# A state-space scan on Trainium2: the product with C taken for two states in one GpSimd instruction

## What was changed

GpSimd no longer multiplies one state by C with an instruction of 128 x 1024 elements, but two neighbouring states with one of 128 x 2048. `prod` holds three pairs of products instead of three single ones. The sum on TensorE runs four steps behind the scan instead of two, and so does VectorE's move of `py`. GpSimd scales its diagonals two pairs ahead of the pair that it multiplies, four to five steps, instead of two steps; both diagonals of a pair are made before a product.

```diff
--- before.py
+++ after.py
@@ -770,8 +770,9 @@
     TILES = TOKENS // T
     GROUP = 4
     CGROUPS = D_STATE // GROUP
-    NDA, NDXB, NDB, NP_ = 3, 3, 2, 3
-    AHEAD, LAG = 2, 2
+    NDA, NDXB, NDB = 3, 3, 2
+    TOGETHER, GROUPS_KEPT = 2, 3
+    AHEAD, LAG = 2, 4
     SUBS_ACT = 3
     STEPS = TILES * D_STATE
     SKIP = 2
@@ -790,7 +791,7 @@
         da = m.sb("s_da", [P, NDA, HALVES, T])
         h = m.sb("s_h", [P, D_STATE, HALVES, T])
         cb = m.sb("s_cb", [P, D_STATE, T])
-        prod = m.sb("s_prod", [P, NP_, HALVES, T])
+        prod = m.sb("s_prod", [P, GROUPS_KEPT, TOGETHER, HALVES, T])
         yt = m.sb("s_yt", [P, SUBS, D_INNER])
         yb = m.sb("s_yb", [P, SUBS, D_INNER])
         db = m.ps("s_db", [P, NDB, HALVES, BANK])
@@ -988,7 +989,7 @@
 
             def multiplied(e, i):
 
-                e.wait_ge(S["prod"], i + 1)
+                e.wait_ge(S["prod"], i // TOGETHER + 1)
 
             def c_loaded(e, g, q):
                 loads = g + 1 if q == CGROUPS - 1 else g
@@ -1080,7 +1081,7 @@
                             for half in range(HALVES):
                                 out = py[:, j // 2, (j % 2) * D_INNER + half * P:(j % 2) * D_INNER + (half + 1) * P]
                                 first = n == 0 and half == 0 and j % 2 == 0
-                                last = e.matmul(out, prod[:, i % NP_, half, j * P:(j + 1) * P], const["eye"][:, :], start=first,
+                                last = e.matmul(out, prod[:, i // TOGETHER % GROUPS_KEPT, i % TOGETHER, half, j * P:(j + 1) * P], const["eye"][:, :], start=first,
                                                 stop=(n == D_STATE - 1), is_transpose=True, skip_group_check=True)
                         last.then_inc(S["summed"], 1)
                         if n == 0 and k == SKIP:
@@ -1184,19 +1185,25 @@
                                                    ALU.mult, ALU.mult)
                         last.then_inc(S["scaled_pool"], 1)
 
-                    for i in range(AHEAD):
-                        scale(i)
-                    for i in range(STEPS):
-                        g, n = divmod(i, D_STATE)
-                        if i + AHEAD < STEPS:
-                            scale(i + AHEAD)
+                    def product(p):
+                        g, n = divmod(TOGETHER * p, D_STATE)
+                        states = slice(n, n + TOGETHER)
                         if n % GROUP == 0:
                             c_loaded(e, g, n // GROUP)
-                        e.wait_ge(S["h"], i + 1)
-                        if i >= NP_:
-                            e.wait_ge(S["summed"], i - NP_ + 1)
-                        e.tensor_tensor(prod[:, i % NP_], h[:, n], cb[:, n, :].unsqueeze(1).to_broadcast([P, HALVES, T]),
+                        e.wait_ge(S["h"], TOGETHER * (p + 1))
+                        if p >= GROUPS_KEPT:
+                            e.wait_ge(S["summed"], TOGETHER * (p - GROUPS_KEPT + 1))
+                        e.tensor_tensor(prod[:, p % GROUPS_KEPT], h[:, states],
+                                        cb[:, states, :].unsqueeze(2).to_broadcast([P, TOGETHER, HALVES, T]),
                                         ALU.mult).then_inc(S["prod"], 1)
+
+                    for i in range(2 * TOGETHER):
+                        scale(i)
+                    for p in range(STEPS // TOGETHER):
+                        for i in range(TOGETHER * (p + 2), TOGETHER * (p + 3)):
+                            if i < STEPS:
+                                scale(i)
+                        product(p)
             end_block(nc, sems)
 
         for k in range(DIRECTIONS):
```

## The program it belongs to

```python
def selective_scan(xs, dts, As, Bs, Cs, Ds, dt_bias):
    delta = softplus(dts + dt_bias)
    def step(h, inp):
        d_t, x_t, B_t, C_t = inp
        dA = exp(d_t[..., None] * As)
        h = dA * h + (d_t * x_t)[..., None] * B_t[:, :, None, :]
        y = einsum('bkdn,bkn->bkd', h, C_t)      # sum over the 16 states
        return h, y
    ...
    return ys + Ds[None, :, :, None] * xs
```

## Where the time went without the edit

| | |
|---|---|
| median of 3 runs | 27252.67 us (27248.71 to 27273.89) |
| span of the profiled execution | 27255.4 us |
| VectorE (DVE) busy | 25541.9 us, 94% |
| TensorE (PE) busy | 24154.8 us, 89% |
| ScalarE (ACT) busy | 23950.4 us, 88% |
| GpSimd (POOL) busy | 22732.5 us, 83% |

### Profiler output for the unedited kernel

How to read it: one execution, slowest core, us unless ns; L and a number is a source line. 1 busy time by engine, 2 the same in 40 slices (tenths; PEclk the granted TensorE clock), 3 DMA queues, 4 the chain that set the end, 5 groups by cost and what they waited for, 6 DMA issues and landing times. The chain is left out here.

```text
span 27255.4 us, 517756 instructions
## 1 busy us (share of the span) xinstructions
PE 24154.8 (89%) x189836; PEld 20228.8 (74%) x189836; DVE 25541.9 (94%) x25237; ACT 23950.4 (88%) x47871; POOL 22732.5 (83%) x17291
## 2 busy tenths in 40 slices
PE   3998789999999989999999888888888888888889
PEld 1776457777777777777777777777777777777777
DVE  7999999999999999999999999999999999999996
ACT  2777459999999999999999999999999999999996
POOL 0000029999999999999999999999999999999996
PEclk7999899999999999999999999999999999999999
DMA  4112333333333344444444434344444444444435
GB/s 162 51 52 75 94 102 134 134 133 135 133 134 132 134 143 148 144 147 144 147 145 146 141 140 142 141 141 142 142 141 140 145 148 144 148 146 145 148 136 199
DMA packets 1529381, 3677.49 MB, mean 135 GB/s; under 512 B 105908, under 2 KB 1156952, under 8 KB 1247192
## 3 DMA queue, kind: packets, MB, share of 16 engines
q1 hardware_dynamic: 1526872, 3644.42, 38.3%
HBM read 3055.75 MB, written 588.25 MB: 134 GB/s over the span
## 5 line engine op out<-in xcount | busy, mean ns | idle before, releaser
L1198 POOL TENSOR_TENSOR s_prod<-s_h,s_cb 128x1024 f32<-128x1024 f32 x8192 | 19555.5, 2387 | 537.3 <-DVE s_h L1166 384.6
L1166 DVE TENSOR_TENSOR_SCAN s_h<-s_da,s_h,s_db 128x512 f32<-128x512 f32 x16256 | 19365.7, 1259 | 534.5 <-PE s_db L1070 497.4
L1127 ACT ACTIVATE s_da<-s_delta,a_neg 128x512 f32<-128x512 f32 x16384 | 10856.6, 712 | 1100.6 <-DVE s_h L1166 1100.4
L1116 ACT ACTIVATE s_dxb<-s_dx,s_btok 128x256 f32<-128x256 f32 x24576 | 10621.5, 498 | 53.1 <-PEq L57 53.1
L1067 PE MATMUL s_db<-eye,s_dxb 128*128 128x128 f32 x49152 | 8273.2, 277 | 2195.0 <-issue 1419.1
L1067 PEld LDWEIGHTS s_db<-eye,s_dxb 128*128 128x128 f32 x49152 | 5605.3, 142 | 4356.4 <-issue 3152.6
L1083 PE MATMUL s_py<-eye,s_prod 128*128 128x128 f32 x65536 | 8494.6, 273 | 10.2 <-POOL s_prod L1198 9.7
L1083 PEld LDWEIGHTS s_py<-eye,s_prod 128*128 128x128 f32 x65536 | 7432.8, 142 | 13.0 <-POOL s_prod L1198 13.0
L1070 PE MATMUL s_db<-s_bdiag,s_dx 128*128 128x128 f32 x32768 | 6338.9, 275 | 0.0
L1070 PEld LDWEIGHTS s_db<-s_bdiag,s_dx 128*128 128x128 f32 x32768 | 4951.9, 191 | 0.0
L1183 POOL TENSOR_SCALAR s_bdiag<-eye,s_btok 128x128 f32<-128x128 f32 x8192 | 3172.1, 387 | 226.9 <-POOLq L57 226.9
(11 more groups left out here) (132 smaller groups left out, 16852.9 us busy)
## 6 DMA issues: line engine op xcount, KB each, us to landing
s_cb<-c_rows SPq DMA_DIRECT2D x2048, 1024.0 KB, 4.7
s_xt<-xc_tok SPq DMA_DIRECT2D x1024, 256.0 KB, 5.3
y<-s_yt SPq DMA_DIRECT2D x1024, 256.0 KB
s_yb<-y SPq DMA_DIRECT2D x768, 256.0 KB, 4.5
xc_own<-s_xc SPq DMA_DIRECT2D x256, 512.0 KB, 3.4
s_xc<-xc_own SPq DMA_DIRECT2D x256, 512.0 KB, 5.6
xc_tok<-c_ot SPq DMA_DIRECT2D x32, 2048.0 KB, 8.5
o_y<-y SPq DMA_DIRECT2D x64, 1024.0 KB, 6.2
```

The costliest lines, as they stand in the source:

```text
L1116: last = e.activation(dxb[:, i % NDXB, j, :], dx[:, g % 2, j, :], ACT.Copy, scale=btok[:, g % 2, j, n:n + 1])
L1127: last = e.activation(da[:, i % NDA, half, :], delta[:, g % 2, half, :], ACT.Exp, scale=wts[k]["a_neg"][:, half, n:n + 1])
L1166: last = e.tensor_tensor_scan(h[:, n, half, flow], da[:, i % NDA, half, flow], db[:, i % NDB, half, flow], first, ALU.mult, ALU.add)
L1198: e.tensor_tensor(prod[:, i % NP_], h[:, n], cb[:, n, :].unsqueeze(1).to_broadcast([P, HALVES, T]), ALU.mult).then_inc(S["prod"], 1)
```

## Forecast, written ahead of the run

GpSimd was taken as nearest to the bound, also holding VectorE up. A tile goes from 45.1 us (41.4 + 1.5 + 2.2) to about 43.3; 1.8 us x 512 = 920 us saved gives 26,330 us, range 26,000 to 26,780.

## On the chip

The kernel now needs 1.8% less time.

The changed kernel takes 26753.3 us (median of 4 runs, 26752.2 to 26755.4) against 27253.2 us. The ratio is 0.9816, with a 95% interval of 0.9802 to 0.983: 500 us less. The forecast of 26,330 us had the direction right, and its range of 26,000 to 26,780 us held the time only just; the gain is a little more than half of the 920 us that were forecast. It is far outside the scatter of a kernel's runs (at most 25 us here for the kernel before), but under 2%. With 2% as the bound between "same" and "faster" the outcome is "same", to which the forecast gave 0.05.

A forecast was written before the change was run, and what follows sets the result against it.

The forecast's parts named there:

- some friction: Among GpSimd, VectorE and TensorE or ScalarE: three engines all near 41.5 us a tile, counted within the 43.3 us after.
- the diagonal queued behind a product: GpSimd's queue in the scans: the scaled diagonal waits behind a product, partly causing VectorE's 2.2 us a tile.
- the wait for the scan's input: VectorE in the scans: 98.7 us in 2000, 2.2 us a tile; part should vanish with diagonals made four states ahead.
- the wait for the sums: VectorE in the scans: 67.4 us in 2000, 1.5 us a tile, from GpSimd's late last product; should vanish.
- The 45.1 us: Time of one 512-token tile before: 16 states of 2.82 us, from 284 GpSimd instructions in 400 us; 512 tiles.
- The shorter instruction: GpSimd's product of 2048 elements: 4.60 us instead of 4.77 a pair, 1.4 us a tile less, GpSimd to 41.8 us.
- The waits that were to stay: VectorE behind TensorE's preparing matmuls: about 1 us a tile remains, within the 43.3 us after.
- the other side through starving in bursts: Products starting after their second state starve TensorE and VectorE; half a microsecond more a tile, about 27,510 us; slower 0.07.

## Review

### Why the prediction was right in direction and gave too much

The forecast was a sum over a tile of 512 tokens: 45.1 us before, made of VectorE's 41.4 us of work and two waits of VectorE, 1.5 us for the sums and 2.2 us for the scan's input; 43.3 us after, with 41.4 us of work, about 1 us of waits behind TensorE's matmuls for the next tile, and some friction; 1.8 us saved, times 512 tiles. Measured were 44.1 and 43.1 us on the mean of the four directions, and 500 us in all.

**The main cause of the gain is the earlier scaling of the diagonals.** Of the diff's three parts, that one alone, put into the kernel before, took it from 27273.9 to 26823.7 us: 450 us, where the whole change gives 500 (520 against that same median). In the kernel before, TensorE often stood idle before a turning (in which it brings a step's scaled input into PSUM), and 315 of 317 such idle times in 2000 us of direction 1 ended 0.1 us after GpSimd had finished a diagonal, which had stood in its queue behind a product of 2.4 us. The tight ring GpSimd, TensorE, VectorE, GpSimd cost GpSimd, which set the pace, 0.75 us of idleness in each tile of direction 1. Two pairs ahead, the diagonals lie ready. The changed kernel with its diagonals only one pair ahead took 29034.4 us. By the Trainium skill's Perfetto Trace Analysis, "Optimization Strategy", one looks for the gaps on the engine one is optimizing for and asks how what it waits for can start sooner. The trace agrees: with the earlier scaling the gap of 0.75 us is gone from GpSimd in direction 1, and its tile went from 43.8 to 42.9 us; the remaining 0.2 us is busy time (43.05 to 42.87 us a tile). The forecast named this cause, the diagonal queued behind a product, but only as a part of the wait for the scan's input, beside the wait for the sums, which it expected to go altogether. That its direction came out right rests on this part.

**The tile was taken from the least typical direction: this is the largest error of the sum.** The 45.1 us and the 3.7 us of waits were read in direction 3 and multiplied by all 512 tiles. Directions 1, 2 and 4 had 43.8, 43.8 and 43.7 us before. The mean start was 1.0 us lower than forecast, some 500 us in all, and the mean end, 43.1 us, only 0.2 lower. In direction 1 VectorE had waits of 27.8 us for the sums and 25.8 us for its input in 2000 us, 1.2 us a tile, beside 42.5 us of work (1942 of 2000 us): 1.8 us could not come from these waits. Directions 1, 2 and 4 gave between 0.9 and 1.0 us, direction 3 gave 1.3. Direction 3 differs by 16 more matmuls a tile on TensorE, which add the input times D to `py` and take 1.95 us; no other direction has them.

**The wait for the sums did not vanish.** The prediction said that VectorE's 1.5 us a tile came from GpSimd's late product and would go with a sum four steps behind. It is 1.65 us in direction 3 after the change (76.0 us in 46 waits), so this term, put at nothing, is why direction 3 ended at 43.8 and not at 43.3 us. Its cause before the change may have been named rightly: with the diagonals early and the sum still two steps behind, the wait was 15.9 us in 2000, and that for the scan's input 100.6. Four steps behind they are 76.0 and 37.5. The later sum brought the wait back with another cause, TensorE's own order: at four steps behind, the tile's last sum comes after the projection of the next tile (1.9 us) and a turning (1.1 us). With five steps behind, the wait in direction 3 halved, to 39.8 us in 2000, and the kernel took 26545.5 us. With the later sum alone in the kernel before, it took 27810.6 us, 540 us slower: this part of the change is no gain by itself, and harmless only once the diagonals are early (26792.3 us with early diagonals, the later sum and single products).

**The shorter instruction: size right, worth wrong.** The prediction reckoned 4.60 us for 2048 elements from two shorter ones, and 1.4 us a tile less on GpSimd, which it called nearest to the bound and kept among three engines near 41.5 us whose friction it counted. The instruction took 4.56 us, and GpSimd's tile did fall to 41.8 us of work. The GPSIMD Engine Reference of the Trainium skill, "Elementwise — side-by-side cycle accounting", has 4497 ns for an addition of 2048 fp32 elements of two tensors, 1.4% under the multiplication in this trace. But two instructions of 1024 in its place, all else as changed, took 26817.0 us: the long one is worth 64 us, where 1.4 us in each of 512 tiles would be 717. Two short ones need 42.9 us a tile, and by chance 42.9 us is just what VectorE with its waits needs in directions 1 and 2; below that, GpSimd's saving becomes idle time. Leaving out half of GpSimd's products altogether took only 12 us off. After the change GpSimd has hardly a part in the friction; VectorE's work and TensorE's order make the tile.

**The waits that were to stay: size right.** About 1 us a tile behind TensorE's preparing matmuls and some friction were forecast; direction 3 has 37.5 us in 92 waits in 2000, 0.8 us a tile, and no other friction than the 1.65 us above. That the time could end on the other side through starving in bursts did not come about with the diagonals two pairs ahead, but the run with one pair ahead shows that this danger was real: 1.8 ms over the kernel before.

That the range held was luck in part: the sum was 423 us off, and the time lies 27 us inside the range's upper end.

Not run: the long instruction and the early diagonals with the sum left two steps behind. How much of the last 70 us (26823.7 to 26753.3) each of the other two parts gives in that order stays open.

### What to carry to other kernels

When an engine makes a small thing that another engine needs and a large thing that nobody needs soon, let the small one run several steps ahead in its queue; put that part alone into the kernel first, for it may be most of the gain (450 of 500 us here). Merging instructions on an engine pays only until the next engine's work plus waits is met. An engine with 98% busy time, as GpSimd had here, is near the bound, but ask what the second one needs, stretch by stretch and in each regime, before its saving is multiplied by all the tiles; read the tile in every direction too, since one of four was 1.3 us longer than the others here. Where a sum is moved later in an in-order queue, look at what now stands ahead of it: with the long instruction and early diagonals, five steps behind instead of four was worth 208 us here.

### What the runs showed that was not expected

- Delaying the sum from two to four steps, with twice the product buffers, made the kernel 540 us slower (27810.6 us), although it only loosens what each engine waits for: the order in TensorE's queue was worth more than the slack.
- On GpSimd two multiplies of 128x1024 one behind the other took 4.70 us from the first's start to the second's end, the one of 128x2048 4.56 us: the second instruction costs 0.14 us.
- The long instruction was worth 64 us with the sum four steps behind and 175 us with it five steps behind (26720.3 to 26545.5 us): what a shorter instruction is worth depends on how fast the others have become.
- A wait that the trace names "issue" was a wait for another engine: 315 of the 317 idle times before a turning in 2000 us of direction 1, most of them named so, ended 0.1 us after GpSimd's diagonal, and they went when the diagonals came earlier.
- GpSimd's new wait of 2.0 us a tile for a free diagonal buffer in direction 3 looked like a cost, but twice the buffers left the time at 26753.2 us.
